# A new order of the layers in the prologue, and of the two units of layer 0, in a three-layer interaction kernel

### What does this kernel compute?

```python
e = jnp.stack([tbl_0[ids[:, 0]], ..., tbl_38[ids[:, 38]]], axis=1)   # 1024 x 39 x 16
x0 = xk = e
for idx, (W, b) in enumerate(params):            # three layers of 128 outputs
    z = jnp.einsum('bhd,bkd,hks->bsd', x0, xk, W) + b[None, :, None]
    z = jax.nn.relu(z)
    if idx != n_layers - 1:
        half = z.shape[1] // 2
        xk = z[:, :half, :]
        direct.append(z[:, half:, :])
    else:
        direct.append(z)
logit = jnp.sum(jnp.concatenate(direct, axis=1), axis=-1)
h = jnp.concatenate([logit, dense_ctx], axis=1)
h = jnp.maximum(h @ W_top1 + b_top1, 0.0)
h = jnp.maximum(h @ W_top2 + b_top2, 0.0)
y = h @ W_top3
```

### What does the change do?

In rounds -2 and -1 the units of layer 1 come ahead of those of layer 0 on every engine; before, this held for round -2 alone. So layer 1 of the second tile runs ahead of layer 0 of the third. In TAKEN the split unit 0a comes ahead of the unsplit 0b, in all rounds; in the first round VectorE also forms 0a's low parts ahead of 0b. In round 29, the first with no tile for layer 0, TensorE takes 2e ahead of 2d. The loops begin a round later, and the turns of the prologue are written out. In the tail one evacuation of layer 2 comes ahead of two high parts.

```diff
@@ -79,7 +79,7 @@
 HIGHS = ["2b", "2d", "2s", "2e", "0a", "1b", "1s", "1d", "1c"]
 OWN_LOWS = ["2s", "2e", "0a", "1s", "1c"]
 POOL_LOWS = ["2b", "2d", "1b", "1d"]
-TAKEN = ["2c", "2b", "2a", "2s", "2d", "2e", "0b", "0a", "1e", "1b", "1s", "1d", "1a", "1c"]
+TAKEN = ["2c", "2b", "2a", "2s", "2d", "2e", "0a", "0b", "1e", "1b", "1s", "1d", "1a", "1c"]
 RING = 4
 
 PARTS = {"0a": 0, "1c": 0, "2b": 1, "2e": 1, "1b": 1, "2d": 2, "1d": 2}
@@ -98,7 +98,13 @@
 def units_of(steps, r):
     units = [u for u in steps if there(r + AHEAD[int(u[0])])]
 
-    return sorted(units, key=lambda u: u[0] != "1") if at(r, -2) else units
+    if at(r, -2) or at(r, -1):
+        units.sort(key=lambda u: u[0] != "1")
+
+    if at(r, WHOLE) and steps is TAKEN:
+        i = units.index("2d")
+        units[i:i + 2] = ["2e", "2d"]
+    return units
 
 
 def count(steps, r, unit=None, of=lambda u: True, ago=0):
@@ -374,9 +380,11 @@
                     rows_free(t + 6, half)
                     gather(t + 6, half, 0, EARLY)
 
-            with pool.Fori(0, WHOLE - 4, 2) as t:
-                for half in range(2):
-                    turn(t + half, half)
+            turn(0, 0)
+            with pool.Fori(1, WHOLE - 5, 2) as t:
+                turn(t, 1)
+                turn(t + 1, 0)
+            turn(TILES - 7, 1)
             turn(TILES - 6, 0, look_up=1)
             turn(TILES - 5, 1, look_up=0)
             turn(TILES - 4, 0, look_up=0)
...
@@ -606,7 +616,7 @@
             def turn(t, half):
                 two, zero, one = there(t), there(t + 3), there(t + 2)
                 if two:
-                    form2(t, half)
+                    form2(t, half, carried=not at(t, 0))
                 if zero:
                     layer0(t, "0a")
                 if two:
@@ -632,29 +642,31 @@
                 if one:
                     form(t, half, "1a", x1)
 
-            for unit in ("0a", "0b"):
-                layer0(-3, unit)
-            low_parts(-3, "0a")
-
-            dve.wait_ge(x1_ready, 2)
-            form(-2, 0, "1b", x1)
-            dve.wait_ge(x1_swapped, 4)
-            form(-2, 0, "1e", x1)
-            form(-2, 0, "1d", x1)
-            stacked_low_parts(-2, "1s")
-            form(-2, 0, "1c", x1)
-            form(-2, 0, "1a", x1)
-            low_parts(-2, "1c")
-            for unit in ("0a", "0b"):
-                layer0(-2, unit)
-            low_parts(-2, "0a")
+            def layer01(t, half):
+                dve.wait_ge(x1_ready, 2 * (t + 3))
+                form(t, half, "1b", x1)
+                dve.wait_ge(x1_swapped, 4 * (t + 3))
+                form(t, half, "1e", x1)
+                form(t, half, "1d", x1)
+                stacked_low_parts(t, "1s")
+                form(t, half, "1c", x1)
+                form(t, half, "1a", x1)
+                low_parts(t, "1c")
+                layer0(t, "0a")
+                layer0(t, "0b")
+                low_parts(t, "0a")
+
+            layer0(FIRST, "0a")
+            low_parts(FIRST, "0a")
+            layer0(FIRST, "0b")
+            layer01(-2, 0)
             sum01(-2, slice(0, HALF))
-
-            turn(-1, 1)
-            with dve.Fori(0, WHOLE - 2, 2) as t:
-                turn(t, 0)
-                turn(t + 1, 1)
-            turn(WHOLE - 1, 0)
+            layer01(-1, 1)
+            sum01(-1)
+            turn(0, 0)
+            with dve.Fori(1, WHOLE - 1, 2) as t:
+                turn(t, 1)
+                turn(t + 1, 0)
             turn(WHOLE, 1)
 
             last = TILES - 1
@@ -716,7 +728,7 @@
 
                 layer = int(unit[0])
                 w_native, native_first, w_hi, w_lo, out_ps = LAYERS[layer]
-                of_layer = [u for u in TAKEN if u[0] == unit[0]]
+                of_layer = [u for u in units_of(TAKEN, t) if u[0] == unit[0]]
                 start, stop = unit == of_layer[0], unit == of_layer[-1]
                 kind, first, end = UNITS[unit]
                 if start and layer == 0 and not at(t, FIRST):
@@ -765,10 +777,10 @@
             for unit in units_of(TAKEN, FIRST):
                 contract(FIRST, unit)
             keep_busy(5)
-            for t in (-2, -1):
+            for t in (-2, -1, 0):
                 for unit in units_of(TAKEN, t):
                     contract(t, unit)
-            with pe.Fori(0, WHOLE) as t:
+            with pe.Fori(1, WHOLE) as t:
                 for unit in TAKEN:
                     contract(t, unit)
             for t in (WHOLE, WHOLE + 1):
@@ -878,6 +890,7 @@
             def factor1(t):
 
                 wait_taken(t, "0a", ago=1)
+                act.wait_ge(native_used, count(TAKEN, t, "0b", of_kind(NATIVE), ago=1))
                 if not at(t, -2):
                     act.wait_ge(prod_ready, count(FORMED, t, "1a", ago=1))
                 next_factor(ps0, b0_sb, x1, x1_ready)
@@ -907,6 +920,7 @@
                 relu(direct01[HIGH, :], ps1[HIGH, :], b1_sb[HIGH, :]).then_inc(direct1_ready, 1)
 
             def outputs2(t):
+                wait_taken(t, "2d")
                 wait_taken(t, "2e")
                 act.wait_ge(sum2_done, t + 1)
                 relu(direct2[:, :], ps2, b2_sb[:, :]).then_inc(direct2_ready, 1)
@@ -941,14 +955,11 @@
                     high_parts(t, "2s")
                 if second:
                     factor2(t)
-                if second and not two:
-                    direct1(t)
-                    factor2_swapped(t)
                 if two:
                     high_parts(t, "2e")
                 if zero:
                     high_parts(t, "0a")
-                if second and two:
+                if second:
                     direct1(t)
                     factor2_swapped(t)
                 if one:
@@ -964,22 +975,33 @@
                     act.wait_ge(own_lo_ready, count(OWN_LOWS, t, "1s"))
                     copy_rep(t + 4)
 
-            high_parts(-3, "0a")
+            high_parts(FIRST, "0a")
 
             factor1(-2)
             direct0(-2)
             factor1_swapped()
-            for unit in ("1b", "1s", "1d", "1c"):
-                high_parts(-2, unit)
-
-            act.wait_ge(own_lo_ready, count(OWN_LOWS, -2, "1s"))
-            copy_rep(1)
-            high_parts(-2, "0a")
-            act.wait_ge(prod_ready, count(FORMED, -2, "0b"))
-            copy_rep(2)
-
-            turn(-1)
-            with act.Fori(0, WHOLE - 1) as t:
+
+            def layer01(t):
+                for unit in ("1b", "1s", "1d", "1c"):
+                    high_parts(t, unit)
+
+                act.wait_ge(own_lo_ready, count(OWN_LOWS, t, "1s"))
+                copy_rep(t + 3)
+                high_parts(t, "0a")
+
+            layer01(-2)
+            factor2(-1)
+            direct1(-1)
+            factor2_swapped(-1)
+            factor1(-1)
+            direct0(-1)
+            factor1_swapped()
+            layer01(-1)
+            act.wait_ge(prod_ready, count(FORMED, -1, "0b"))
+            copy_rep(3)
+
+            turn(0)
+            with act.Fori(1, WHOLE - 1) as t:
                 turn(t)
             turn(WHOLE - 1)
             turn(WHOLE)
@@ -1027,9 +1049,9 @@
                     act.wait_ge(h2_done, M2 * n + m + 1)
                     relu(h2[:, m, n, :], ps[:, BANKS2[n][m], :], bt2_sb[:, m:m + 1]).then_inc(h2_ready, 1)
 
+            outputs2(last - 1)
             high_parts(last, "2b")
             high_parts(last, "2d")
-            outputs2(last - 1)
             h1_outputs(0, 0)
             h1_outputs(0, 1)
             high_parts(last, "2s")
```

More of the change, by code:

```diff
@@ L491, in turn @@
                     reload_rotations(t, half)
-            with sp.Fori(0, WHOLE - 4, 2) as t:
-                turn(t, 0)
-                turn(t + 1, 1)
+            turn(0, 0)
+            with sp.Fori(1, WHOLE - 5, 2) as t:
+                turn(t, 1)
+                turn(t + 1, 0)
+            turn(TILES - 7, 1)
             for t in range(WHOLE - 3, TILES - 2):
@@ L633, in turn @@
                     form(t, half, "1a", x1)
-            for unit in ("0a", "0b"):
-                layer0(-3, unit)
-            low_parts(-3, "0a")
-            dve.wait_ge(x1_ready, 2)
-            form(-2, 0, "1b", x1)
-            dve.wait_ge(x1_swapped, 4)
-            form(-2, 0, "1e", x1)
-            form(-2, 0, "1d", x1)
-            stacked_low_parts(-2, "1s")
-            form(-2, 0, "1c", x1)
-            form(-2, 0, "1a", x1)
-            low_parts(-2, "1c")
-            for unit in ("0a", "0b"):
-                layer0(-2, unit)
-            low_parts(-2, "0a")
-            sum01(-2, slice(0, HALF))
-            turn(-1, 1)
-            with dve.Fori(0, WHOLE - 2, 2) as t:
-                turn(t, 0)
-                turn(t + 1, 1)
-            turn(WHOLE - 1, 0)
+            def layer01(t, half):
[15 more added lines that the diff above has]
+            layer01(-2, 0)
+            sum01(-2, slice(0, HALF))
+            layer01(-1, 1)
+            sum01(-1)
+            turn(0, 0)
+            with dve.Fori(1, WHOLE - 1, 2) as t:
```

(2 more changed lines are left out.)

### Where does the old version spend its time?

How to read it: one execution, slowest core, us unless ns; L and a number is a source line. 1 busy time by engine, 2 the same in 40 slices (tenths; PEclk the granted TensorE clock), 3 DMA queues, 4 the chain that set the end, 5 groups by cost and what they waited for, 6 DMA issues and landing times.

```text
span 1249.7 us, 14494 instructions
## 1 busy us (share of the span) xinstructions
PE 1183.7 (95%) x3982; PEld 751.6 (60%) x3982; DVE 1125.9 (90%) x702; ACT 820.9 (66%) x904; POOL 978.8 (78%) x457
## 2 busy tenths in 40 slices
PE   2666999999999999999999999999999999999889
PEld 1334666666666666666666666666666666666556
DVE  2656999999999999999999999999999999998883
ACT  1445676767666766777666767676667767676473
POOL 6638988888888888888888888888888888556440
PEclk9979999999999999999999999999999999999899
DMA  7972667655556777656556777555556776552100
GB/s 171 237 175 57 146 158 154 144 129 129 129 131 133 158 158 154 139 126 129 131 129 141 158 157 155 133 121 135 128 129 151 158 156 153 127 115 62 30 1 1
DMA packets 65550, 163.23 MB, mean 131 GB/s; under 512 B 20865, under 2 KB 38305, under 8 KB 53250
## 3 DMA queue, kind: packets, MB, share of 16 engines
q1 hardware_dynamic: 55298, 160.45, 57.0%
q0 software_dynamic: 10240, 2.64, 2.0%
HBM read 158.67 MB, written 4.20 MB: 130 GB/s over the span
## 4 chain that ended last, share of the span: by engine, by line
PE 85%; POOL 6%; DMA 3%; issue 2%; DVE 2%; ACT 1%; SPq 1%; POOLq 0%; ACTq 0%; DVEq 0%
PE ps L742 38%; PE ps L746 15%; PE ps L747 14%; PE ps L748 14%; POOL gathered L328 3%; POOL parts_lo L318 2%; DMA x_rows<-gathered 2%; PE ps L736 1%; PE ps L735 1%; DMA gathered<-table,rows_sb 1%; DVE prod L542 1%; ACT parts_hi L835 1%; ACT ps L832 1%; SPq L446 0%; DVE parts_hi L665 0%
## 5 line engine op out<-in xcount | busy, mean ns | idle before, releaser
L542 DVE TENSOR_TENSOR prod<-x_spread,ps 128x2048 f32<-128x2048 f32 (+1 forms) x384 | 718.0, 1925 | 19.8 <-POOL parts_lo L318 11.2
L318 POOL TENSOR_TENSOR parts_lo<-prod,parts_hi 128x2048 fp32r<-128x2048 f32 x128 | 586.9, 4597 | 144.1 <-ACT parts_hi L835 143.5
L835 ACT ACTIVATE parts_hi<-prod 128x2048 fp32r<-128x2048 f32 (+1 forms) x224 | 398.7, 1792 | 331.4 <-DVE prod L542 213.5
L742 PE MATMUL ps<-prod,w_sb 128*128 128x512 f32 x1216 | 551.8, 595 | 21.6 <-DVE prod L542 18.7
L328 POOL DMA_INDIRECT gathered<-table,rows_sb x320 | 389.2, 1216 | 89.0 <-issue 83.8
L746 PE MATMUL ps<-parts_lo,w_hi 128*128 128x512 f32 x832 | 380.4, 457 | 19.1 <-POOL parts_lo L318 17.5
L742 PEld LDWEIGHTS ps<-prod,w_sb 128*128 128x128 f32 x1216 | 231.1, 190 | 253.4 <-issue 228.7
L747 PE MATMUL ps<-parts_hi,w_lo 128*128 128x512 f32 x832 | 326.7, 393 | 0.0
L748 PE MATMUL ps<-parts_hi,w_hi 128*128 128x512 f32 x832 | 326.1, 392 | 0.0
L832 ACT ACTIVATE ps<-ps,b_sb 32x512 f32<-32x512 f32 (+1 forms) x384 | 247.7, 645 | 39.2 <-DVE prod L542 19.5
L746 PEld LDWEIGHTS ps<-parts_lo,w_hi 128*128 128x128 f32 x832 | 157.5, 189 | 93.9 <-POOL parts_lo L318 34.1
(11 more groups left out here) (57 smaller groups left out, 195.6 us busy)
## 6 DMA issues: line engine op xcount, KB each, us to landing
x_spread<-x_rows SPq DMA_DIRECT2D x256, 256.0 KB, 5.8
x_rot<-x_rows SPq DMA_DIRECT2D x32, 768.0 KB, 9.5
x_rot<-x_rows SPq DMA_DIRECT2D x32, 576.0 KB, 6.4
x_spread<-x_rows SPq DMA_DIRECT2D x128, 128.0 KB, 5.4
x_rot<-x_rows SPq DMA_DIRECT2D x32, 256.0 KB, 9.9
x_rep<-x_rows SPq DMA_DIRECT2D x32, 192.0 KB
x_rot<-x_rows SPq DMA_DIRECT2D x32, 192.0 KB, 6.8
gathered<-table,rows_sb POOLq DMA_INDIRECT x320
```

The costliest lines, as they stand in the source:

```text
L318: nc.gpsimd.tensor_tensor(parts_lo[:, i, 0:n, :], prod[:, slot(t, unit), 0:n, :], parts_hi[:, i, 0:n, :].bitcast(F32), ALU.subtract).then_ ...
L542: last = nc.vector.tensor_tensor(prod[:, slot(t, unit), c:c + m, :], left(c, m), right(c, m), ALU.mult)
L742: mm = nc.tensor.matmul(out_ps, w_native[:, c - native_first, :], prod[:, slot(t, unit), c - first, :], start=begin, stop=finish)
L835: return nc.scalar.activation(dst, src, ACT.Copy)
```

### What were the times without the change?

| what | value |
|---|---|
| time, median of three runs | 1249.72 us (1248.65 to 1251.22) |
| time of the profiled execution | 1251.52 us |
| its span, first to last instruction | 1249.7 us |
| TensorE matmuls busy | 1183.7 us, 95% |
| VectorE busy | 1125.9 us, 90% |
| ScalarE busy | 820.9 us, 66% |
| GpSimd busy | 978.8 us, 78% |
| one evacuation of an accumulator to a factor, by ScalarE (mean) | 0.645 us |
| one indirect gather of GpSimd (mean) | 1.216 us |
| one low part of GpSimd (mean) | 4.597 us |
| TensorE busy from 310 to 1100 us | 789.9 of 790 us |

### What happened to the run time?

About level: a run takes 0.23% less time than it did.

The changed kernel took 1248.11 us (median of 20 runs, 1244.84 to 1250.06) beside 1250.99 us of the kernel before (median of 20 runs): a ratio of 0.9977, interval 0.9968 to 0.9986. That is a gain of 2.9 us where 6.2 us were forecast. The profiled execution of the changed kernel took 1249.78 us, with a span of 1248.0 us; the span before was 1249.7 us.

A forecast was written before the change was run, and what follows sets the result against it. TensorE sets the pace from about 130 us, so the gain lies in the prologue: waits of 3.5 + 7 + 3.5 us plus one or two replace 20, gaining 5, with less half clock 6; 1243.5 us, range 1239.5 to 1248.5.

The forecast's parts named there:

- Taking 0a ahead of 0b costs nothing in the full rounds: Full rounds: 0a's low parts come about 2 us before TensorE asks, so the flip should cost nothing.
- The tail moves by under 1 us: Tail, after the full rounds: the change was to move its time by under 1 us.
- the strongest way to the other side: Full rounds: 0a's margin is missing, 28 rounds wait 0.3 us each, ending near 1252 us; chance of slower 0.07.
- TensorE's wait of 8.7 us for GpSimd's low parts of layer 2 in round 0 goes, as the gathers ahead of them are over by then: Prologue, 110 to 130 us: GpSimd's earlier low parts let gathers finish before layer 2 asks, so the 8.7 us should go.
- In the prologue TensorE waits 3.5 us for 0a's low parts twice, and its wait of 11.3 us for layer 0 of the third tile becomes one of 7: Prologue: split unit first costs TensorE some 3.5 us in each of two rounds; the 11.3 us wait becomes some 7 us.

### Why was the prediction right in direction and wrong in size?

The prediction was faster by 6.2 us, all of it from the prologue, with no cost in the full rounds and less than 1 us in the tail. The measured gain was 2.9 us (1250.99 to 1248.11 us), and its parts were quite others: by the traces of the two kernels the prologue gave 0.7 us, the full rounds took 5.9 us, the tail gave 7.0 us.

**The main cause of the outcome: taking 0a first slowed the full rounds by a quarter of a microsecond each, and that ate nearly the whole gain of the tail.** With 0b put back ahead of 0a in the full rounds alone the kernel took 1241.73 us: it lies 7.9 us below the kernel before that ran beside it (1249.59 us), where the changed kernel lies 2.9 us below (1250.99 us). So the full rounds cost 5.0 us by the medians. The two edits of the tail alone, on the kernel before, gained 5.3 us (1249.59 to 1244.29 us). By subtraction 2.6 us are left for the prologue.

That the direction came out right was luck: by these medians the prologue and the full rounds together lose some 2.4 us (an estimate; no such kernel was run), and only the tail, which the prediction put at under 1 us, turned that into a gain. That the time lies just within the stated range has the same reason.

- *Taking 0a ahead of 0b costs nothing in the full rounds*: this step failed. The prediction looked for the wait at 0a, asked whether its low parts come in time, and estimated a margin of 2 us. They do come in time: in the full rounds TensorE waits for no low part of VectorE. The cost is at the other end: 0b finishes nine passes later, its product buffer comes free later, VectorE waits 0.73 us for it with product 1c, and all behind it in VectorE's and GpSimd's order shifts. This closes a loop over two rounds of 71.03 us, against 70.53 us of TensorE's own work, so TensorE waits 0.53 us in every second round, 13 times. That the loop is the cause, and not the order itself, is shown by a kernel that keeps 0a first and only moves one of GpSimd's ten gathers out of the loop: 1240.18 us, with VectorE's 0.73 us unchanged and TensorE's waits gone. The prediction named a loss of 0.3 us in every full round as the strongest way to the other side, which is almost the size; the reason that it gave, a missing margin for 0a's low parts, was the wrong one.
- *The tail moves by under 1 us*: failed; its two edits alone gained 5.3 us. One made 2e free the place that 1b's parts need before 2d was taken, and a wait of 4.09 us, with a granted clock of 0.50 behind it, shrank to 1.41 us; the other took away a wait of 2.96 us for an evacuation. Both waits stand in the trace of before, at 1170 and 1211 us; the prediction did not weigh them.
- *TensorE's wait of 8.7 us for GpSimd's low parts of layer 2 in round 0 goes, as the gathers ahead of them are over by then*: half failed. The gathers were indeed over before layer 2 asked, at 112 us, but the wait was 5.26 us still, for a new reason: on ScalarE the high parts of 2b stand behind evacuations of a layer 0 that TensorE, now later with it, had not finished. With those high parts put first in round 0 alone the kernel took 1240.49 us instead of 1248.11, and the wait was gone.
- *In the prologue TensorE waits 3.5 us for 0a's low parts twice, and its wait of 11.3 us for layer 0 of the third tile becomes one of 7*: right, with 3.52, 3.52 and 7.33 us. What was left out is the granted clock behind the two short waits, 0.50 through 0a's passes, and a gain of 4.6 us in the first round, where 0a now runs while 0b's rotations are still landing.

So the new order of the prologue brought little, and the gain that was measured is in the main that of the tail, less the loss of the full rounds.

### What carries over to other kernels?

When a saturated engine takes two units in another order, ask of both what their ends release: the unit that moves back holds its buffer longer, and where buffers go round, that delay travels through every engine's order until it comes back. Add up such a loop, over as many rounds as it takes to close, and set it beside the same rounds of the engine that paces; where the two are close, as 71.03 and 70.53 us were here, a shift of 2 us decides. And read every part of a diff as a change of its own: here two small edits of the tail, worth 5.3 us, outweighed the new order of the prologue, with 2.6 us.

### What did the runs show that was not expected?

After equal waits of TensorE of 3.52 us the granted clock of 0.50, its level of 1.2 GHz, did not come at the same point and did not last equally long. In the changed kernel TensorE was granted 0.50 from 107.6 to 113 us, right behind the second such wait, and 0.78 from 113 to 115 us. In the kernel with 0b put back ahead of 0a in the full rounds, which has the same prologue, the clock was still 1.00 from 105 to 106 us, right behind that wait, 0.57 in the next microsecond, 0.50 from 107 to 109 us and 0.72 from 109 to 110 us. The runs do not show why.

With an unchanged prologue TensorE's stacked unit of layer 1 in round 1 began at 185.44 us in one profile (the changed kernel) and at 181.35 and 182.23 us in two others (0b put back; one more gather moved out of the loop). So this prologue differed by up to some 4 us between executions, and one profile's 0.7 us of gain in it is no close measure: the profiled execution of the changed kernel took 1.7 us more than the median of its runs, that with 0b put back 2.3 us less. The medians suggest some 2.6 us (the kernel with 0b put back gains 7.9 us, that with the tail's edits alone 5.3).
